# Fetching some gathered chunks from another queue in a graph network's edge passes

**Profiler page.** The page is one execution under the profiler, slowest core; times in us unless marked ns, Lnnn a source line. Parts: engine busy times, 40 slices in busy tenths (PEclk is TensorE's granted clock), DMA queues, the critical chain, the costliest instruction groups (busy, mean ns, idle before and its releaser), DMA issues. The chain is left out here.

```text
span 11452.6 us, 156659 instructions
## 1 busy us (share of the span) xinstructions
PE 7307.9 (64%) x35154; PEld 5333.3 (47%) x35154; DVE 6556.8 (57%) x24796; ACT 5937.0 (52%) x15606; POOL 8143.1 (71%) x8549
## 2 busy tenths in 40 slices
PE   4444444434444446778878888888888875666556
PEld 3333333323333336777777765555555542222223
DVE  4555565565555556788888877444444463333334
ACT  3565565546556555555655555444444443333333
POOL 4777777667777775677777744777777747777776
PEclk9655555555555557899999998777777787777777
DMA  4111111121111114555555533333333331111112
GB/s 97 32 32 32 32 32 32 29 67 32 32 32 32 32 32 121 173 165 165 165 165 166 165 110 100 109 105 107 108 105 106 105 95 53 54 54 54 54 53 68
DMA packets 760824, 945.31 MB, mean 83 GB/s; under 512 B 266032, under 2 KB 549504, under 8 KB 745163
## 3 DMA queue, kind: packets, MB, share of 16 engines
q0 software_dynamic: 292864, 549.20, 18.5%
q1 hardware_dynamic: 467036, 386.09, 11.2%
HBM read 861.13 MB, written 88.72 MB: 83 GB/s over the span
## 5 line engine op out<-in xcount | busy, mean ns | idle before, releaser
L1239 POOL DMA_INDIRECT rows<-table,src_idx x3328 | 3145.3, 945 | 1034.0 <-issue 1028.1
L1435 PE MATMUL window<-hot,rows 128*66 128x128 f32 x6656 | 1656.4, 422 | 784.6 <-ACT hot L1410 783.9
L1239 POOL DMA_INDIRECT rows<-kv_rows,src_idx x1664 | 1578.4, 949 | 510.9 <-issue 505.5
L1239 POOL DMA_INDIRECT rows<-h_rows,src_idx x1664 | 1571.6, 944 | 520.2 <-issue 487.3
L1239 POOL DMA_INDIRECT rows<-zs_rows,src_idx x1664 | 1571.9, 945 | 518.4 <-issue 513.8
L1435 PEld LDWEIGHTS window<-hot,rows 128*66 128x66 f32 x6656 | 1280.8, 223 | 910.2 <-ACT hot L1410 889.5
L1410 ACT ACTIVATE hot<-hot,weight,minus 128x128 f32<-128x128 f32 x3328 | 1369.7, 482 | 134.9 <-DVE rescale L1377 114.0
L1318 DVE SCALAR_TENSOR_TENSOR picked<-iota_ps,local,acc 128x128 f32<-128x128 f32 x3328 | 1138.2, 342 | 388.6 <-issue 369.2
L2442 DVE TENSOR_TENSOR acc<-acc,window 128x128 f32 x1664 | 479.3, 288 | 1324.3 <-PE count L2473 1316.4
L2472 PEld LDWEIGHTS window<-hot,rows 128*128 128x128 f32 x3328 | 555.9, 253 | 1427.4 <-DMA rows<-h_rows,src_idx 1397.8
L2472 PE MATMUL window<-hot,rows 128*128 128x128 f32 x3328 | 659.1, 359 | 844.5 <-DMA rows<-h_rows,src_idx 818.4
(11 more groups left out here) (229 smaller groups left out, 15216.9 us busy)
## 6 DMA issues: line engine op xcount, KB each, us to landing
q_win<-q_rows SPq DMA_DIRECT2D x1664, 64.0 KB
start<-start_row SPq DMA_DIRECT2D x104, 1024.0 KB
rows<-table,src_idx POOLq DMA_INDIRECT x3328
rows<-kv_rows,src_idx POOLq DMA_INDIRECT x1664
rows<-zs_rows,src_idx POOLq DMA_INDIRECT x1664
rows<-h_rows,src_idx POOLq DMA_INDIRECT x1664
seg_start<-start_row SPq DMA_DIRECT2D x208, 64.0 KB
acc<-dst_row SPq DMA_DIRECT2D x10, 1250.0 KB, 6.4
```

Source lines behind the costliest of these rows:

```text
L1239: pool.indirect_dma_start(out=self.rows[slot][:, k, :], out_offset=None, in_=table[:, :], in_offset=bass.IndirectOffsetOnAxis(ap=src_idx[: ...
L1435: last = nc.tensor.matmul(window[0:ROW1, j, k % QUAD, :], gathers.of(g - 1)[:, k, :], hot[j][:, k % QUAD, :], start=True, stop=True)
```

**Starting point.**

| | us |
|---|---|
| median of 3 runs (lowest, highest) | 11449.36 (11449.34, 11451.13) |
| the profiled execution | 11454.76 |
| its span in the profile | 11452.6 |
| busy POOL (GpSimd) | 8143.1 (71%) |
| busy PE (TensorE) | 7307.9 (64%) |
| busy DVE (VectorE) | 6556.8 (57%) |
| busy ACT (ScalarE) | 5937.0 (52%) |

**Computes.**

```python
def gat_conv(x, src, dst, W, a_src, a_dst, b, n_nodes):
    h = x @ W
    alpha_src = h @ a_src
    alpha_dst = h @ a_dst
    e = jax.nn.leaky_relu(alpha_src[src] + alpha_dst[dst], NEG_SLOPE)
    m = jax.ops.segment_max(e, dst, num_segments=n_nodes)
    ex = jnp.exp(e - m[dst])
    s = jax.ops.segment_sum(ex, dst, num_segments=n_nodes)
    alpha = ex / (s[dst] + EPS)
    out = jax.ops.segment_sum(alpha[:, None] * h[src], dst, num_segments=n_nodes)
    return out + b
...
def _L3_gnn_ref(x, edge_src, edge_dst):
    gathered = x[edge_src]
    sums = jax.ops.segment_sum(gathered, edge_dst, num_segments=n)
    counts = jax.ops.segment_sum(jnp.ones(edge_dst.shape, dtype=x.dtype), edge_dst, num_segments=n)
    denom = jnp.maximum(counts, 1.0)[:, None]
    return sums / denom
...
x = x + _L0_gnn_ref(h, edge_index, ...)   # two gat_conv
x = x + _L1_gnn_ref(h, edge_index, ...)   # transformer
x = x + _L2_gnn_ref(h, edge_weight, src, dst, ...)   # maximum
x = x + _L3_gnn_ref(h, src, dst)   # mean
```

**Modification.** In the two GAT passes and the mean pass every fifth group from 5 to 100 (20 groups of 104) becomes a target: GpSimd leaves out its 16th chunk. SyncE reads the 128 source indices of that chunk into SBUF, loads them into registers four at a time, and starts one DMA for each row into a side buffer, a fifth of the rows (25 or 26) in each of the five groups before and up to the target. Two groups later in its own order it copies the side buffer into the chunk's place with one DMA, and the readers of the chunk wait for that copy as well. In all five edge passes the three chunks of padding are not gathered.

```diff
--- before.py
+++ after.py
@@ -1213,20 +1213,70 @@
 
 
     rows_in = [[nc.alloc_semaphore(f"rows_in{n}_{j}") for j in range(QUADS)] for n in range(RING)]
-    fills = [0] * RING
+    landed_rows = [[0] * QUADS for _ in range(RING)]
+    REAL = -(-E // P)
+
+    def real_chunks(g, j):
+        return max(0, min(QUAD, REAL - g * G - j * QUAD))
     class Gathers:
 
-        def __init__(self, rows):
-            self.rows, self.before = rows, list(fills)
-            for slot in range(len(rows)):
-                fills[slot] += len(range(slot, NG, len(rows)))
+        EVERY = 5
+
+        def __init__(self, rows, by_row=False):
+            self.rows, self.at = rows, {}
+            self.targets = [g for g in range(self.EVERY, NG - 2, self.EVERY) if real_chunks(g, QUADS - 1) == QUAD] if by_row else []
+            for g in range(NG):
+                for j in range(QUADS):
+                    landed_rows[g % len(rows)][j] += 16 * (real_chunks(g, j) - (j == QUADS - 1 and g in self.targets))
+                    self.at[g, j] = landed_rows[g % len(rows)][j]
 
         def of(self, g):
             return self.rows[g % len(self.rows)]
 
+        def by_row(self, ctx, table, used, per_group):
+
+            self.table, self.used, self.per_group = table, used, per_group
+            self.placed = sem(ctx, "placed")
+            self.side = [sbuf(ctx, f"side{n}", [P, table.shape[1]]) for n in range(2)]
+            self.index = [sbuf(ctx, f"index{n}", [1, P], i32) for n in range(2)]
+            self.index_in, self.fetched = ([sem(ctx, f"{name}{n}") for n in range(2)] for name in ("index_in", "fetched"))
+
+        def load_index(self, sp, i):
+            if i < len(self.targets):
+                first = (self.targets[i] * G + G - 1) * P
+                sp.dma_start(self.index[i % 2][:], t["src"][first:first + P].rearrange("(a n) -> a n", a=1)).then_inc(self.index_in[i % 2], 16)
+
+        def fetch(self, sp, g):
+
+            i, part = divmod(g - 1, self.EVERY)
+            if g < 1 or i >= len(self.targets):
+                return
+            if part == 0:
+                sp.wait_ge(self.index_in[i % 2], 16 * (i // 2 + 1))
+                if i >= 2:
+                    self.landed(sp, self.targets[i - 2], QUADS - 1)
+                self.load_index(sp, i + 1)
+            steps = P // QUAD
+            for step in range(part * steps // self.EVERY, (part + 1) * steps // self.EVERY):
+                _, at = nc.values_load_multi_w_load_instructions(
+                    self.index[i % 2][0:1, step * QUAD:(step + 1) * QUAD], engines=SP_ONLY, min_val=0, max_val=N - 1,
+                    skip_runtime_bounds_check_because="a src")
+                for n in range(QUAD):
+                    p = step * QUAD + n
+                    sp.dma_start(self.side[i % 2][p:p + 1, :], self.table[ds(at[n], 1), :]).then_inc(self.fetched[i % 2], 16)
+
+        def place(self, sp, g):
+
+            if g - 2 in self.targets:
+                i, target = self.targets.index(g - 2), g - 2
+                sp.wait_ge(self.fetched[i % 2], 16 * P * (i // 2 + 1))
+                wait(sp, self.used, (target - len(self.rows) + 1) * self.per_group)
+                sp.dma_start(self.of(target)[:, G - 1, :], self.side[i % 2][:]).then_inc(self.placed, 16)
+
         def landed(self, eng, g, j):
-            slot = g % len(self.rows)
-            eng.wait_ge(rows_in[slot][j], (self.before[slot] + g // len(self.rows) + 1) * (16 * QUAD))
+            eng.wait_ge(rows_in[g % len(self.rows)][j], self.at[g, j])
+            if j == QUADS - 1 and g in self.targets:
+                eng.wait_ge(self.placed, 16 * (self.targets.index(g) + 1))
 
         def run(self, pool, used, per_group, table):
 
@@ -1236,6 +1286,8 @@
                     if k % QUAD == 0:
 
                         wait(pool, used, (g - len(self.rows)) * per_group + (k // QUAD + 1) * per_group // QUADS)
+                    if g * G + k >= REAL or k == G - 1 and g in self.targets:
+                        continue
                     pool.indirect_dma_start(out=self.rows[slot][:, k, :], out_offset=None, in_=table[:, :],
                                             in_offset=bass.IndirectOffsetOnAxis(ap=src_idx[:, g * G + k:g * G + k + 1], axis=0)
                                             ).then_inc(rows_in[slot][k // QUAD], 16)
@@ -1253,7 +1305,7 @@
         with Phase() as ctx:
             begun = sem(ctx, "begun")
             sm = Softmax(ctx, 1, begun)
-            gathers = Gathers([sbuf(ctx, f"rows{n}", [P, G, ROW1]) for n in range(SLOTS)])
+            gathers = Gathers([sbuf(ctx, f"rows{n}", [P, G, ROW1]) for n in range(SLOTS)], by_row=True)
             local = sbuf(ctx, "local", [P, NCH])
             copies = sbuf(ctx, "copies", [P, NCH])
             base = sbuf(ctx, "base", [1, NCH], i32)
@@ -1274,6 +1326,7 @@
             first, steps = sem(ctx, "first"), sem(ctx, "steps")
             distance, hot_ready, summed, added = (sem(ctx, n) for n in ("distance", "hot_ready", "summed", "added"))
             AFTER = {1: "score", 3: "last", 5: "running", 7: "shift", 11: "scales", 14: "weights"}
+            gathers.by_row(ctx, table1, summed, QUADS)
             with nc.Block() as block:
                 @block.sync
                 def _(sp):
@@ -1286,8 +1339,12 @@
                         sp.dma_start(weight_row[0:E], t["edge_weight"]).then_inc(copied, 16)
                         sp.dma_start(weight_row[E:EP].rearrange("(a n) -> a n", a=1), pad_weight[:]).then_inc(copied, 16)
 
+                    gathers.load_index(sp, 0)
+
                     def body(g, slot):
+                        gathers.place(sp, g)
                         sm.load(sp, g, slot)
+                        gathers.fetch(sp, g)
                         if first:
                             ap = chunk_starts(g)
                             by_head = bass.AP(ap.tensor, ap.offset, [list(ap.ap[0]), [0, HEADS], list(ap.ap[1])])
@@ -2395,7 +2452,7 @@
 
         with Phase() as ctx:
             begun = sem(ctx, "begun")
-            gathers = Gathers([sbuf(ctx, f"rows{n}", [P, G, C_IN]) for n in range(SLOTS)])
+            gathers = Gathers([sbuf(ctx, f"rows{n}", [P, G, C_IN]) for n in range(SLOTS)], by_row=True)
             local = [sbuf(ctx, f"local{n}", [P, G]) for n in range(SLOTS)]
             base = sbuf(ctx, "base", [1, NCH], i32)
             hot = [sbuf(ctx, f"hot{j}", [P, QUAD, P]) for j in range(QUADS)]
@@ -2404,11 +2461,18 @@
             fixed_in = sem(ctx, "fixed_in")
             local_in = [sem(ctx, f"local_in{m}") for m in range(SLOTS)]
             distance, hot_ready, summed, added = (sem(ctx, n) for n in ("distance", "hot_ready", "summed", "added"))
+            gathers.by_row(ctx, h3_rows, summed, QUADS)
             with nc.Block() as block:
                 @block.sync
                 def _(sp):
                     sp.dma_start(base[:], win_base.rearrange("(a c) -> a c", a=1)).then_inc(fixed_in, 16)
-                    groups_loop(sp, lambda g, slot: load_edges(sp, g, slot, local, dst_local, local_in, hot_ready))
+                    gathers.load_index(sp, 0)
+
+                    def body(g, slot):
+                        gathers.place(sp, g)
+                        load_edges(sp, g, slot, local, dst_local, local_in, hot_ready)
+                        gathers.fetch(sp, g)
+                    groups_loop(sp, body)
 
                 @block.scalar
                 def _(act):
```

**After the run.** Run time went down by 0.82%.

| | before | after |
|---|---|---|
| median, us (8 runs each) | 11450.24 | 11355.8 |
| lowest to highest | 11447.72 to 11453.22 | 11350.31 to 11361.06 |
| span of the profiled execution | 11452.6 | 11354.1 |

The ratio is 0.9918, with a 95% interval of 0.9907 to 0.9929: 94.4 us less, by the medians.

The account below looks back on a forecast made before the run. The prediction took GpSimd's gathers, one every 1.248 us, to set the pace of the changed passes: 74.9 us from rows plus 18.7 from padding is 93.6, less 5 is 89 us gained, so 11360 us, between 11346 and 11385.

Parts of the forecast that it names:

- The two terms of the gain: Edge passes: 60 fetched-chunk gathers left out save 74.9 us, 15 padding gathers 18.7 us, together 93.6 us.
- the small term against it: Passes with fetched rows: extra waits and small packets that slow the gathers take back some 5 us.
- One step for each gather left out: Passes touched: GpSimd's gathers set the pace, so each one omitted saves 1.248 us while 6 us of slack last.
- 18.7 us from the padding, 74.9 from the rows: Three padding chunks in five passes save 15 steps, 18.7 us; 20 gathers in three passes save 60 steps, 74.9 us.
- a gain from the passes' ends: Rival forecast for leaving out only padding: shorter last groups start the next phase earlier, 40 us or more; no chance given.
- SyncE has room, closely: Passes with fetched rows: at 0.59 us each, rows take SyncE 15 us, other issues about 2, within a group's 20.
- 5 us given back: Passes with fetched rows: an allowance of some 5 us for extra waits and small packets slowing the gathers.
- The copy into place comes about 20 us before it is needed: Passes with fetched rows: the side buffer's copy into the chunk's place comes about 20 us before its use.
- The other side: Three passes: rows cost SyncE 0.9 us, a group 25 us, each pass 520 us more, kernel about 13000 us; slower: 0.07.

**Why the prediction was right.**

The two terms of the gain held, and the small term against it was too large. The main cause of the gain is that GpSimd's gathers set the pace of all five edge passes, and 75 of them are gone: 75 steps of 1.248 us make 93.6 us, and the kernel went from 11450.24 to 11355.8 us, 94.4 us less.

- *One step for each gather left out.* The forecast took the pace of all passes from GpSimd, one gather every 1.248 us, with VectorE or TensorE waiting for the rows. The time from a pass's first gather to its last fell by 27.7, 28.4, 3.9, 3.9 and 28.4 us, 92.3 in all, 1.23 us for each of 75 gathers. VectorE's wait for the rows in a GAT group went from 6.0 us to 5.8: the slack was far from used up.
- *18.7 us from the padding, 74.9 from the rows.* With the padding alone left out the kernel was 20.1 us faster (9 to 31 by the interval), with the 60 fetched chunks alone 75.8 us (55 to 93). Neither part needs the other, and the 40 us that a gain from the passes' ends would have given with the padding alone lie outside.
- *SyncE has room, closely.* The forecast read 0.59 us for a DMA with an address from a register off the transformer pass; the new rows cost 0.55 us. It put 15 us of rows and 2 us of other issues in a group; SyncE's waits in 1700 us of the first GAT pass fell from 1546 us (with the fetch taken out) to 252 us, which is 15.2 us of new work for a group and about 3 us to spare.
- *5 us given back.* The forecast took 5 us off for extra waits and for small transfers that slow the gathers. Nothing of it shows: with the fetch, the copy and the waits for it all taken out the ratio to before was 0.9917, and with them it is 0.9918. These ratios are good to 0.2% only, but the passes' stretches of gathering agree: without the fetch they are 1.0, 0.9 and 1.7 us shorter in the three passes concerned, and 3.4 and 1.5 us shorter in the two where SyncE had nothing new to do. The gathers' durations (945 ns) do not change beside the small transfers. Without this term the forecast would have been 11356 us instead of 11360. Against each other the whole times of the two kernels are known to some 12 us, so they can't tell these two forecasts apart.
- *The copy into place comes about 20 us before it is needed.* In the first GAT pass 18 of the 20 copies were issued 16 us before VectorE began on their group, the first only 7 us before: less than forecast, and enough.
- *The other side,* SyncE at 0.9 us a row as the new pace-setter, did not come, but the mechanism is real and near. With a target in every fourth group instead of every fifth (32 rows in a group instead of 25.6) SyncE took 20.7 to 20.8 us for a group of the GAT passes against GpSimd's 19.66, and the kernel took 11532 us, slower than before; with every third group 27 us and 13056 us. In both VectorE waited for the copy, 26.6 and 39.8 us at the longest, while in the changed kernel it never does.

The Trainium skill's page GPSIMD Engine Reference says in its Key points that GpSimd is the only option for indirect and gather DMAs. SyncE issued none of that kind here, but it did the same job with plain ones: it fetched 7,680 rows by addresses from registers, at 0.55 us a row, or 70 us for a chunk that GpSimd issues in 1.25 us. So GpSimd stays the engine for gathers, and SyncE's idle time is worth one chunk in 80 in three of the five passes. The Trainium skill's page DMA: Bandwidth & Descriptors says in its section "Issuing engines are not separate DMA queues" that starting DMAs on several engines saves only the issuing time on the sequencer, usually small beside the DMA. Here that issuing time was the pace of the passes, and the 60 moved chunks saved 75.8 us of it.

**What to carry to other kernels.**

Where one engine issues at a constant step and the others wait for it in every group, each issue left out is worth the whole step, not the instruction's duration (1.248 us, not the 945 ns in its row), and issues that fetch only padding are the cheapest to leave out. Work may go to an idle engine at a much worse price for each row, as long as its sum for a group stays below the group's time: work it out with every DMA that the engine issues in the group included, since here 24 and 28 rows in turn (17 us in the mean) were free and 32 in every group made the whole kernel slower than before. Whether single groups may go over while the mean stays under was not tried. Spread the work over the groups, and read the room left from the new helper's own waits.

**What was not expected of the hardware.**

The limit is sharp. From every fifth group to every fourth, SyncE's work for a group of a GAT pass grew from about 17 us to 20.7 or 20.8, and the kernel went from 0.8% faster to 0.7% slower than before. Up to three groups of lead, and the slack with it, bought only about 10 us in a pass of 2140. The rest of the trace did as its rows said; 7,680 single-row DMAs, with 24,120 more packets on SyncE's queue, left GpSimd's step of 1.25 us as it was.
